# Routing and experts of a mixture-of-experts layer as one stage, with 39 row tiles and shared semaphore clears

**Profiler page.** One profiled execution on the slowest core, in us unless ns is written; L12 is line 12 of the kernel. 1 busy time (PEld: TensorE's weight loads), 2 busy tenths in 40 slices (PEclk: granted clock), 3 DMA queues, 4 the chain that ended last, 5 costly groups with the idle time before them and its releaser, 6 DMA issues. The chain is left out here.

```text
span 1818.2 us, 44170 instructions
## 1 busy us (share of the span) xinstructions
PE 1726.2 (95%) x17268; PEld 1309.9 (72%) x17268; DVE 977.6 (54%) x3150; ACT 637.1 (35%) x1886; POOL 347.4 (19%) x426
## 2 busy tenths in 40 slices
PE   7999999799999799999999997999999898999997
PEld 4777777689998555555555554677777687999996
DVE  4666666466664557676776765566666670111110
ACT  3666667344443100000000001666766621111111
POOL 1111111246554000000000001111111112333332
PEclk9999999999999889999999999999999988999998
DMA  3101011600000100000000000101015025666662
GB/s 116 37 25 37 25 27 36 188 3 3 3 3 7 33 1 0 1 1 1 1 1 0 1 1 24 36 25 37 25 37 203 19 85 178 178 186 179 175 175 59
DMA packets 56010, 98.64 MB, mean 54 GB/s; under 512 B 8064, under 2 KB 33024, under 8 KB 55808
## 3 DMA queue, kind: packets, MB, share of 16 engines
q1 hardware_dynamic: 48128, 86.39, 15.0%
q0 software_dynamic: 7680, 9.45, 3.4%
HBM read 87.43 MB, written 9.44 MB: 53 GB/s over the span
## 5 line engine op out<-in xcount | busy, mean ns | idle before, releaser
L1219 PE MATMUL switch_m_ps<-switch_held_wqkv,switch_xnT 128*128 128x384 f32 x1024 | 362.2, 492 | 0.0
L1219 PEld LDWEIGHTS switch_m_ps<-switch_held_wqkv,switch_xnT 128*128 128x128 f32 x1024 | 190.6, 193 | 136.8 <-issue 46.8
L474 ACT ACTIVATE x_probs<-x_masked,x_negpeak 128x256 f32<-128x256 f32 x512 | 253.4, 498 | 34.0 <-DVE x_negpeak L578 33.9
L578 DVE CUSTOM_DVE_ANT_0 x_masked<-x_score_ps,x_unmask 128x256 f32<-128x256 f32 x512 | 193.6, 416 | 84.6 <-PE x_score_ps L397 84.2
L1381 DVE SCALAR_TENSOR_TENSOR switch_qkv<-switch_m_ps,switch_route,switch_qkv 128x384 f32<-128x384 f32 x240 | 148.3, 618 | 113.1 <-PE switch_m_ps L1219 111.3
L1895 PEld LDWEIGHTS moe_h_ps<-moe_xsT,moe_held_w 128*128 128x128 f32 x1280 | 149.1, 192 | 2.7 <-DVE moe_xsT L1938 0.8
L1895 PE MATMUL moe_h_ps<-moe_xsT,moe_held_w 128*128 128x128 f32 x1280 | 149.5, 275 | 0.5 <-DVE moe_xsT L1938 0.5
L407 PE MATMUL x_turn_ps<-res_ident,x_probs 128*128 128x128 f32 x1024 | 142.2, 276 | 4.4 <-DVE x_probsT L585 4.1
L1907 PE MATMUL moe_y_ps<-moe_held_w,moe_hiddenT 128*128 x640 | 144.6, 379 | 0.0
L407 PEld LDWEIGHTS x_turn_ps<-res_ident,x_probs 128*128 128x128 f32 x1024 | 115.7, 143 | 38.1 <-issue 17.9
L1442 DVE SCALAR_TENSOR_TENSOR res_x<-switch_o_ps,switch_route,res_x 128x256 f32<-128x256 f32 x256 | 123.8, 484 | 32.4 <-PE switch_o_ps L1259 25.3
(11 more groups left out here) (290 smaller groups left out, 2544.7 us busy)
## 6 DMA issues: line engine op xcount, KB each, us to landing
moe_held_w<-in_L_ffn_w SPq DMA_DIRECT2D x40, 1024.0 KB, 5.3
x_ctxT<-in_ctx_T SPq DMA_DIRECT2D x32, 512.0 KB, 3.8
moe_held_w<-in_L_ffn_w SPq DMA_DIRECT2D x1, 8192.0 KB, 28.3
switch_held_wo<-in_L_ffn_o_proj SPq DMA_DIRECT2D x1, 2048.0 KB, 18.1
out<-res_x SPq DMA_DIRECT2D x8, 256.0 KB, 2.5
rows<-self_normed SPq DMA_DIRECT2D x8, 256.0 KB, 2.2
res_x<-in_x SPq DMA_DIRECT2D x2, 896.0 KB, 8.1
moe_held_xs<-rows,moe_held_source POOLq DMA_INDIRECT x40, 2.9
```

The lines of the kernel that those rows point to most:

```text
L474: ins = nc.scalar.activation(probs[n][:, j, b, :], masked[n][:, j, b, :], ACT.Exp, bias=negpeak[n][:, j, b:b + 1], scale=-1.0, accum_out=t ...
L578: ins = nc.vector.tensor_tensor_reduce(masked[n][:, j, b, :], score_ps[j][:, b * KEYS:(b + 1) * KEYS], unmask[:, :], 1.0, HUGE, ALU.add, A ...
L1219: mm = nc.tensor.matmul(m_ps[e % M_BANKS][:, 0:3 * FFN_HEAD], xnT[:, u, k, :], wqkv[:, e, k, :], start=k == 0, stop=k == KC - 1)
```

**Timings so far.**

| what | before |
|---|---|
| time, median of 3 runs | 1819.96 us |
| the profiled execution: its own time, and its span | 1820.46 us, 1818.2 us |
| TensorE busy | 1726.2 us (95% of the span) |
| VectorE busy | 977.6 us (54%) |
| ScalarE busy | 637.1 us (35%) |
| GpSimd busy | 347.4 us (19%) |
| first product in the expert stage: 1280 instructions | 149.5 us |
| second product in the expert stage: 640 instructions | 144.6 us |
| scatters, 40 issues on GpSimd | 63.5 us busy, 1586 ns each |

**Reference program.**

```python
def _L1_attn_ref(x):
    scores = jnp.einsum('bld,bmd->blm', x, x)
    scores = jax.nn.softmax(scores, axis=1)
    return jnp.einsum('blm,bmd->bld', scores, x)

def _L1_ffn_ref(x, gate_w, w1, w2):      # w1: 8 x 256 x 1024, w2: 8 x 1024 x 256
    gate_logits = jnp.einsum('bnd,de->bne', x, gate_w)
    gate_probs = jax.nn.softmax(gate_logits, axis=-1)
    top_k_probs, top_k_idx = jax.lax.top_k(gate_probs, TOP_K)
    top_k_weights = top_k_probs / jnp.sum(top_k_probs, axis=-1, keepdims=True)
    comb = jnp.sum(jax.nn.one_hot(top_k_idx, E, dtype=x.dtype) * top_k_weights[..., None], axis=2)
    h = jax.nn.gelu(jnp.einsum('bnd,edf->benf', x, w1))
    expert_out = jnp.einsum('benf,efd->bend', h, w2)
    return jnp.einsum('bne,bend->bnd', comb, expert_out)

x = x + _L0_xattn_ref(_layernorm(x), ctx, ctx, mask, ...)
x = x + _L0_attn_ref(_layernorm(x), ...)
x = x + _L0_ffn_ref(_layernorm(x), ...)
x = x + _L1_xattn_ref(_layernorm(x), ctx, ctx, ...)
x = x + _L1_attn_ref(_layernorm(x))
x = x + _L1_ffn_ref(_layernorm(x), gate_w, w1, w2)
```

**Modification.** The expert stage becomes a class whose five engine programs are called at the end of those of `self_and_route`, inside the same block; the hidden rows and transposed rows take the place of the buffer `in_place`, and the banks are those of the routing. All four first gathers are issued once the list of rows is there. The number of row tiles is 39. A stage can hand its semaphores to a keeper, which clears them at its own end.

```diff
-    def __init__(self, nc, ctx, tag):
+    def __init__(self, nc, ctx, tag, keeper=None):
         self.nc, self.ctx, self.tag, self.sems = nc, ctx, tag, []
+        self.kept = self.sems if keeper is None else keeper.kept
         ctx.callback(self.clear)
...
     def sem(self, name):
-        self.sems.append(self.nc.alloc_semaphore(f"{self.tag}_{name}"))
-        return self.sems[-1]
+        self.kept.append(self.nc.alloc_semaphore(f"{self.tag}_{name}"))
+        return self.kept[-1]
...
-        st = Stage(nc, ctx, "switch")
+        st = Stage(nc, ctx, "switch", res.held)
...
-ROW_TILES = -(-((CHOSEN * TOKENS + MOE * (P - 1)) // P) // 2) * 2
+ROW_TILES = (CHOSEN * TOKENS + MOE * (P - 1)) // P
...
-EXPERT_WEIGHTS, GATHERED, GATHERED_AHEAD = 3, 4, 2
+EXPERT_WEIGHTS, GATHERED = 3, 4
...
+class Experts:
+    def __init__(self, st, nc, res, a, rows, out, banks, marks):
...
+        self.hiddenT = [marks[:, i * FC:(i + 1) * FC, :] for i in range(2)]
+        self.xsT = [marks[:, 2 * FC + i * KC:2 * FC + (i + 1) * KC, :] for i in range(2)]
+        self.x_ps, self.h_ps, self.y_ps = banks
...
+    def sync(self, sp):
+        res, a = self.res, self.a
+        sp.wait_ge(self.s_owner, 1)
+        for j in range(ROW_TILES):
+            after(sp, self.s_h, 2 * (j - EXPERT_WEIGHTS + 1))
+            first_weights(sp, res, a, j)
+
+    def gpsimd(self, pool):
...
+        pool.wait_ge(self.s_rows, 16 * PAIRS_OF_TILES)
+        pool.wait_ge(self.s_source, 1)
+        for j in range(GATHERED):
+            gathered(j)
+        pool.wait_ge(self.s_token, 1)
+        pool.wait_ge(self.s_begun, 16 * PAIRS_OF_TILES)
+        for j in range(ROW_TILES):
...
+    def tensor(self, pe):
...
+        pe.wait_ge(self.s_owner, 1)
+        keep_busy(nc, res.ident, self.h_ps[0], 24)
+        turned(0)
+        hidden(0, between=1)
+        for j in range(ROW_TILES):
...
-        st = Stage(nc, ctx, "self")
+        st = Stage(nc, ctx, "self", res.stage)
...
+        experts = Experts(st, nc, res, a, rows, out, (logit_ps, out_ps, (turns_ps, score_ps[1])), in_place)
...
-                sp.wait_ge(s_owner, 1)
-                for j in range(EXPERT_WEIGHTS):
-                    first_weights(sp, res, a, j)
-                sp.wait_ge(s_begun, 16 * PAIRS_OF_TILES)
+                experts.sync(sp)
...
-                pool.wait_ge(s_rows, 16 * PAIRS_OF_TILES)
-                pool.wait_ge(s_source, 1)
-                for j in range(GATHERED_AHEAD):
-                    gathered_rows(pool, res, rows, j)
+                experts.gpsimd(pool)
...
-                keep_busy(nc, res.ident, score_ps[0], 8)
+                experts.tensor(pe)
...
-        cross = [CrossWeights(Stage(nc, ctx, f"x{layer}_weights"), a, layer) for layer in range(2)]
+        cross = [CrossWeights(Stage(nc, ctx, f"x{layer}_weights", st), a, layer) for layer in range(2)]
...
-                delta = DeltaWeights(Stage(nc, layer, "delta_weights"), a)
+                of_layer = Stage(nc, layer, "layer")
+                delta = DeltaWeights(Stage(nc, layer, "delta_weights", of_layer), a)
...
-                held = Stage(nc, layer, "switch_held")
+                held = res.held = Stage(nc, layer, "switch_held", of_layer)
...
-        moe = Stage(nc, ctx, "moe_held")
+        moe = Stage(nc, ctx, "moe_held", st)
...
             self_and_route(nc, res, a, rows, out)
-            moe_experts(nc, res, a, rows, out)
```

More of the change, by code:

```diff
@@ L1489, in pairs_in_order, with owner_of, first_weights, gathered_rows @@
                 step(name, u)
+def owner_of(eng, res, j):
+    return eng.value_load(res.owner[0:1, j:j + 1], min_val=0, max_val=MOE - 1)
+def first_weights(sp, res, a, j):
+    weights = a["L1_ffn_w1"].rearrange("e (k p) f -> e p k f", p=P)
+    sp.dma_start(res.w1[j % EXPERT_WEIGHTS][:, :, :],
+                 weights[bass.ds(owner_of(sp, res, j), 1)].rearrange("a p k f -> (a p) k f")).then_inc(
+                     res.s_w1[j % EXPERT_WEIGHTS], 16)
+def gathered_rows(pool, res, rows, j):
+    pool.indirect_dma_start(res.xs[j % GATHERED][:, :], None, rows,
+                            bass.IndirectOffsetOnAxis(res.source[:, j:j + 1], 0)).then_inc(res.s_xs[j % GATHERED], 16)
@@ new lines, with gathered, turned, hidden @@
+class Experts:
+    def __init__(self, st, nc, res, a, rows, out, banks, marks):
+        self.nc, self.res, self.a, self.rows, self.out = nc, res, a, rows, out
+        self.y = [st.sb(f"y{i}", [P, DIM]) for i in range(2)]
+        self.hiddenT = [marks[:, i * FC:(i + 1) * FC, :] for i in range(2)]
+        self.xsT = [marks[:, 2 * FC + i * KC:2 * FC + (i + 1) * KC, :] for i in range(2)]
+        self.x_ps, self.h_ps, self.y_ps = banks
+        self.s_turn, self.s_xsT, self.s_h, self.s_hiddenT, self.s_y, self.s_y_sb, self.s_added = (
+            st.sem(f"moe_{n}") for n in ("turn", "xsT", "h", "hiddenT", "y", "y_sb", "added"))
+        self.s_owner, self.s_source, self.s_token = st.sem("owner"), st.sem("source"), st.sem("token")
+        self.s_rows, self.s_begun = st.sem("rows"), st.sem("begun")
+    def sync(self, sp):
[5 more added lines that the diff above has]
+    def gpsimd(self, pool):
+        res, rows, out = self.res, self.rows, self.out
+        def gathered(j):
+            after(pool, self.s_turn, j - GATHERED + 1)
+            gathered_rows(pool, res, rows, j)
+        pool.wait_ge(self.s_rows, 16 * PAIRS_OF_TILES)
[5 more added lines that the diff above has]
+        for j in range(ROW_TILES):
+            pool.wait_ge(self.s_y_sb, j + 1)
+            after(pool, self.s_added, 16 * j)
+            pool.indirect_dma_start(out, bass.IndirectOffsetOnAxis(res.token[:, j:j + 1], 0), self.y[j % 2][:, :], None,
+                                    bounds_check=TOKENS - 1, oob_is_err=False,
+                                    compute_op=ALU.add).then_inc(self.s_added, 16)
+            if j + GATHERED < ROW_TILES:
+                gathered(j + GATHERED)
+        pool.wait_ge(self.s_added, 16 * ROW_TILES)
+    def tensor(self, pe):
+        nc, res = self.nc, self.res
+        def turned(j):
+            pe.wait_ge(self.res.s_xs[j % GATHERED], 16 * (j // GATHERED + 1))
+            after(pe, self.s_xsT, j)
+            for k in range(KC):
+                mm = nc.tensor.transpose(self.x_ps[:, k * P:(k + 1) * P], self.res.xs[j % GATHERED][:, k * P:(k + 1) * P],
+                                         res.ident[:])
+            mm.then_inc(self.s_turn, 1)
+        def hidden(j, between=None):
+            pe.wait_ge(self.s_xsT, j + 1)
+            pe.wait_ge(self.res.s_w1[j % EXPERT_WEIGHTS], 16 * (j // EXPERT_WEIGHTS + 1))
+            for n in range(2):
+                after(pe, self.s_hiddenT, 2 * (j - 1) + n + 1)
+                for f in range(FC // 2):
+                    at = (n * (FC // 2) + f) * P
+                    for k in range(KC):
+                        mm = nc.tensor.matmul(self.h_ps[n][:, f * P:(f + 1) * P],
+                                              self.res.w1[j % EXPERT_WEIGHTS][:, k, at:at + P], self.xsT[j % 2][:, k, :],
+                                              start=k == 0, stop=k == KC - 1)
+                mm.then_inc(self.s_h, 1)
+                if n == 0 and between is not None:
+                    turned(between)
+        def out(j):
+            e = owner_of(pe, res, j)
+            pe.wait_ge(self.s_hiddenT, 2 * (j + 1))
+            after(pe, self.s_y_sb, j - 1)
+            for f in range(FC):
+                mm = nc.tensor.matmul(self.y_ps[j % 2][:, 0:DIM], self.hiddenT[j % 2][:, f, :],
+                                      res.w2[:, bass.ds(e * FC + f, 1), :].rearrange("p a d -> p (a d)"),
+                                      start=f == 0, stop=f == FC - 1)
+            mm.then_inc(self.s_y, 1)
+        pe.wait_ge(self.s_owner, 1)
[3 more added lines that the diff above has]
+        for j in range(ROW_TILES):
+            if j + 1 < ROW_TILES:
+                hidden(j + 1)
+            if j + 2 < ROW_TILES:
+                turned(j + 2)
+            out(j)
+    def scalar(self, act):
+        nc = self.nc
+        for j in range(ROW_TILES):
+            after(act, self.s_y, j - 1)
+            for n in range(2):
+                act.wait_ge(self.s_h, 2 * j + n + 1)
+                half = self.hiddenT[j % 2][:, n * (FC // 2):(n + 1) * (FC // 2), :]
+                nc.scalar.activation(half.rearrange("p f q -> p (f q)"), self.h_ps[n][:, :],
+                                     ACT.Gelu_apprx_tanh).then_inc(self.s_hiddenT, 1)
+    def vector(self, dve):
+        nc, res = self.nc, self.res
+        def turned(j):
+            dve.wait_ge(self.s_turn, j + 1)
+            after(dve, self.s_h, 2 * (j - 1))
+            nc.vector.tensor_copy(self.xsT[j % 2][:, :, :].rearrange("p k q -> p (k q)"),
+                                  self.x_ps[:, 0:DIM]).then_inc(self.s_xsT, 1)
+        for j in range(2):
+            turned(j)
+        for j in range(ROW_TILES):
+            if j + 2 < ROW_TILES:
```

(54 more changed lines are left out.)

**Forecast.** TensorE was taken to set the pace, one row tile every 7.25 us, after a wait for the first gather. Gains of 7.7 + 7.2 + 1.4 = 16.3 us gave 1803.6 us, range 1800.0 to 1807.0.

**After the run.** Faster: a run takes 0.81% less time than it did.

The changed kernel takes 1806.53 us (median of four, 1803.91 to 1807.82), the kernel before 1819.97 in the same comparison. The ratio of the means is 0.9919, with a 95% interval of 0.9899 to 0.9939: faster by 14.7 us of 1820, somewhere between 11 and 18. (The medians differ by 13.4 us.)

What follows compares the result with a forecast made beforehand.

Steps and rivals of the forecast that it cites:

- The boundary: Between routing and experts: without the stage boundary the first transpose moves from 1514.9 to 1507.2 us, a gain of 7.7 us.
- a loss of 2 to 3 us: First gathered tile: TensorE, idle between dummies and gather, may get a lower clock and lose 2 to 3 us.
- The slow gather: Start of the experts: beside three 1 MB weight loads the first gather takes 6.7 us, not the median 2.9.
- The forecast's other branch: Start of the experts: the gather lands at the median, the dummies decide (1505 us), a gain of 2 us more.
- The tile: Expert stage: 39 row tiles instead of 40 take one period off the TensorE stream, 7.2 us.
- The rival that waits on shared buffers could lengthen each tile: Expert tiles: waits on reused routing buffers and banks add 0.5 us to each of 39, about 1823 us; slower 0.02.
- The clears: Two clears with barriers fall away after the switch stage, three at the end, about 0.3 us each: about 1.4 us.

**Why the prediction was right, and where it was off.**

The kernel got faster, from 1819.97 to 1806.53 us where 1803.6 was forecast, inside the range of 1800 to 1807 but near its upper end. That it fell inside is in part luck: the stages ahead of the change, with the same work, took up to 6 us more or less from one execution to the next. The main cause has two parts, read from the two traces, and each was taken out in a run of its own. One row tile less took 7.24 us off the stretch from the first to the last scaled tile (a tile is scaled behind its second product); with 40 tiles put back into the changed kernel that stretch was 278.55 us again instead of 271.30. The removed stage boundary took 5.54 us off the way from the first dummy product behind the routing (dummy products keep TensorE busy, and nobody reads them) to the first scaled tile: 28.03 to 22.49. With two stages kept, and 39 tiles and shared clears, that way was 27.32 us. These are stretches of one profiled execution each. The total times of these two runs (0.9935 and 0.9920 of the kernel before, against 0.9919, each uncertain by 0.002) can't tell them from the changed kernel.

**The boundary, 7.7 us forecast, 5.54 measured.** The mechanism was right, its size was not. The forecast took TensorE straight into the dummy products and let it wait for the first gather, which was given the longest landing of the old trace, 6.7 us; it took 7.1, and the first transpose of a gathered tile came 7.3 us earlier counted from the dummies. The term that was missing from the sum is the clock. The dummies ended 2.92 us ahead of the gather, and while the first products ran the granted clock fell to 0.50; from the first transpose to the first scaled tile it took 14.00 us, in the kernel before 12.24. With 36 dummy products instead of 24, TensorE stayed busy and at 1.00, and it took 12.31. The forecast named a loss of 2 to 3 us for this as a mere possibility with no row behind the figure, and left it out of the sum; it was 1.7 us. The Trainium skill, "TensorE: Matmul & The Clock Gate", section "Loop structure matters more than you think", says that matmuls which follow a long wait for a transfer run with the lower clock; the 0.50 behind the wait of 2.92 us agrees.

**What held the boundary** the forecast did not say, and that was the weak step: it priced the wait as the end of one stage and the start of the next. It was one instruction, GpSimd's drain at the end of its program for the stage, 7.7 us long because two gathers had been issued just ahead of it; it ended 0.1 us after the second one had landed. With no gather issued ahead of the old boundary the drain took 34 ns, and the kernel before, otherwise untouched, reached its first scaled tile after 23.53 us; its total time fell to 0.9975 of what it was (0.9963 to 0.9988), the same 4.5 us. So 4.5 of the 5.54 us can be had with the two stages kept. Joining them is worth about 1 us more in these profiles, hardly beyond the 0.7 us by which this way differed between two kernels with the same code in it. The change also moved the expert stage's own dummy products, which took 5.6 us behind the old boundary with the first gather already landed; no run leaves out those alone. The drain could not be seen in the busy rows: the issue of a gather shows as 1.23 us on GpSimd. The Trainium skill, "Perfetto Trace Analysis", section "DMA Instruction — SWDGE (GPSIMD)", says that the profile ends such an instruction when its descriptors are written, not when the data have moved; 1.23 us of issue beside 7.1 us to landing agrees.

**The slow gather** was forecast rightly, with its reason: three weight loads of 1 MB are under way beside it. With the second and third load held back until the first gather had landed, it landed after 3.6 us instead of 7.1, TensorE didn't wait and kept its clock, and the first scaled tile came after 18.87 us instead of 22.49. The forecast's other branch (a gather that lands early, so that the dummies decide) is what that kernel shows.

**The tile, 7.2 us forecast, 7.24 measured** on its stretch, at an unchanged period of 7.25 us. What of it reaches the end is less sure: with 40 tiles put back the way from the last scaled tile to the end was 2.2 us shorter, by a shorter drain of GpSimd. The rival that waits on shared buffers could lengthen each tile has no support: with the buffers and banks of the routing, the tiles run at the same pace.

**The clears, 1.4 us forecast** for five that fall away at about 0.3 us (which is rather 1.5). The boundary behind the switch stage got 0.8 us shorter with one clear instead of three, and behind GpSimd's last drain the program ended after 1.0 us instead of 1.9. So about 1.7 us in all; 0.4 us came back because the last scatter waited longer for the one before it. The clears were not undone in a run of their own, but the wait behind the switch stage was 2.11 and 2.12 us in the two profiles with clears of their own and 1.31 in all five with shared ones. At the end, four clears against one, on GpSimd in the kernel before and after:

```profile
L44 POOLq EVENT_SEMAPHORE_RANGE_CLEAR  x4: 46/57/72, 1816.6 to 1817.9; - x4
```

```profile
L45 POOLq EVENT_SEMAPHORE_RANGE_CLEAR  x1: 348/348/348, 1804.8 to 1804.8; - x1
```

The one clear of many semaphores is longer itself, 348 ns for 57. The four stand about 430 ns apart; what is saved is mostly what lies between them, among it a barrier each.

Adding up the two profiles: 5.54 + 7.24 + 0.43 = 13.2 us gained from the dummies on, and 0.5 us lost ahead of them, where stages with the same work ran at a somewhat lower granted clock (0.96 for 0.99 over the first 320 us). That gives the 12.7 us between the two spans.

**What to carry to other kernels.**

Look for the drain of an engine at a stage's end before pricing the boundary: a gather issued just ahead of it is no head start if the barrier must wait for it to land (7.7 us here, 34 ns without). Size dummy products by the arrival of the data they bridge, not by the boundary they replace, since the pause in between was paid again at half the clock (1.7 us). And put a small transfer that the next step waits for ahead of large ones that it doesn't need yet: 3.6 us instead of 7.1, at the price of a pause of 0.92 us later, when the weights held back were wanted.

**What the runs showed of the hardware.**

GpSimd's drain at the very end of the program took 6.4 us in the kernel before and in the changed one, although the last scatter had already landed, 2.7 us after its issue and 0.2 us before the drain began:

```profile
L1852 POOLq DRAIN  x1: 6417/6417/6417, 1809.9 to 1809.9; - x1
```

```profile
L1678 POOLq DRAIN  x1: 6422/6422/6422, 1798.0 to 1798.0; - x1
```

In the changed kernel with 40 tiles it took 3.7 us:

```profile
L1678 POOLq DRAIN  x1: 3727/3727/3727, 1805.9 to 1805.9; - x1
```

The kernel before with its gathers behind the boundary showed 3.7 us as well, and the other three kernels with 39 tiles 6.3 to 6.4. What the drain does in that time, and why it differs by 2.7 us, stays open; no run was made for it. It is time at the end in which no engine computes.
